# A graph network kernel: scatters before powers, block 0 read in four columns, ten early units

## The edit

GpSimd's order changes in the last round (scatters before the base step with its power) and in round 0 (all four gathers first, and no casts of `we2`). VectorE makes the casts of two chunks of `we2` in their place. Layer one of round 0 uses four PSUM banks, with ScalarE's first activations ahead of its second ones. The zeros for block 0 are written in round 1 instead of round 0. Block 0 is read in four columns with a semaphore each. ScalarE splits late messages before its base step. PLAIN goes from 11 to 10 and PROMPT from 8 to 7, and the late units start 3.6 ticks apart instead of 4. Only the declarations of semaphore names are left out here.

```diff
@@ -51,14 +51,18 @@
     RING = 4
     HALF_TIME = J * ROUNDS
     SECOND = HALF_TIME
-    PLAIN, PROMPT = 11, 8
+    PLAIN, PROMPT = 10, 7
     EARLY = {"load": 0, "stats": 3, "second": 4, "var": 5, "pow": 6, "shift": 7, "norm": 8, "late": 9, "store": 10}
     LATE = {"stats": 7, "second": 8, "third": 9, "var": 9, "pow": 9, "shift": 10, "norm": 11, "late": 12, "store": 11}
     FIRST_LATE = SECOND - 6
+
+    def late_offset(u):
+        return 18 * (u - PLAIN) // 5
+
     STEP_TICK = [{step: 4 + 3 * u + n for step, n in EARLY.items()} if u < PLAIN else
-                 {step: FIRST_LATE + J * (u - PLAIN) + n for step, n in LATE.items()} for u in range(UNITS)]
+                 {step: FIRST_LATE + late_offset(u) + n for step, n in LATE.items()} for u in range(UNITS)]
     for u in range(PLAIN, UNITS):
-        STEP_TICK[u]["load"] = SECOND + (J * (u - PLAIN) - 6 if u > PLAIN + 2 else 2 * (u - PLAIN))
+        STEP_TICK[u]["load"] = SECOND + (late_offset(u) - 6 if u > PLAIN + 3 else 2 * (u - PLAIN))
     assert STEP_TICK[PROMPT - 1]["store"] < HALF_TIME - J
 
 
@@ -173,7 +177,7 @@
             "sorted_low_ready sorted_ready far_added own_ready shift_mm next_ready before_ready store_index_ready "
             "attr_T_hi_ready attr_T_lo_ready h_mm h_hi_ready h_silu h_lo_ready ef_mm msg_ready "
             "base_added base_mean base_square base_stats base_aggr base_var_ready base_rstd_ready base_shift_ready base_rows "
-            "zeros_set zeros_out late_hot_ready late_below late_index_ready late_high late_low late_out first_in wn1_low_pool "
+            "zeros_set zeros_out late_hot_ready late_below late_index_ready late_high late_low late_out wn1_low_pool "
             "mask_mm mask_copied same_T_mm same_T_ready same_out t_mm scan_done agg_hi_ready agg_lo_ready u_mm u_hi_ready u_silu u_lo_ready "
             "xs_biased y_mm z_ready out_mean out_square out_stats out_aggr out_var_ready out_rstd_ready out_shift_ready out_rows"
         ).split()}
@@ -184,6 +188,7 @@
         mask_in = [sem(f"mask_in{b}") for b in range(2)]
         msgs_in = [sem(f"msgs_in{b}") for b in range(2)]
         base_in = [sem(f"base_in{b}") for b in range(RING)]
+        first_in = [sem(f"first_in{c}") for c in range(C)]
         we2_in = [sem(f"we2_in{c}") for c in range(C)]
         base_plain = [sem(f"base_plain{b}") for b in range(RING)]
         base_stored = [sem(f"base_stored{b}") for b in range(RING)]
@@ -279,6 +284,9 @@
         def mask_bank(m):
             return s_bank[3 if m == 1 else 2]
 
+        def h_bank(m, c):
+            return s_bank[c] if m == 0 and c >= 2 else y_bank[c % 2]
+
         def hi_T_bank():
             return s_bank[0][0:HI, 0:256].bitcast(BF16).rearrange("p (k e) -> p k e", k=J)[:, :, 0:RP]
 
@@ -298,8 +306,10 @@
 
             def load_msgs(m):
                 if m == 0:
-                    sp.dma_start(msgs[:, 0, :, :], msg_rows[0:M, :].rearrange("(k p) h -> p k h", p=P)
-                                 ).then_inc(s["first_in"], 16)
+                    for c in range(C):
+                        w = slice(P * c, P * c + P)
+                        sp.dma_start(msgs[:, 0, :, w], msg_rows[0:M, w].rearrange("(k p) h -> p k h", p=P)
+                                     ).then_inc(first_in[c], 16)
                     return
                 if m >= 2:
                     sp.wait_ge(s["t_mm"], C * (m - 1))
@@ -360,14 +370,16 @@
             sp.dma_start(wn2_raw, wn2.rearrange("(c p) n -> p c n", p=P)).then_inc(s["wn2_in"], 16)
             sp.dma_start(bn2_row[:, :], bn2.rearrange("(o h) -> o h", o=1).broadcast_to([P, H])
                          ).then_inc(s["bn2_in"], 16)
-            sp.wait_ge(s["zeros_set"], 1)
-            zeros = squares[:, 0:2, :].rearrange("p a h -> p (a h)").bitcast(F32)
-            sp.dma_start(msg_rows[0:M, :].rearrange("(k p) h -> p k h", p=P),
-                         zeros.unsqueeze(1).broadcast_to([P, J, H])).then_inc(s["zeros_out"], 16)
             for m in range(ROUNDS):
                 for j in range(J):
                     if j == 1 and m + 2 < ROUNDS:
                         load_attr(m + 2)
+                    if m == 1 and j == 1:
+                        sp.wait_ge(s["zeros_set"], 1)
+                        sp.wait_ge(s["msg_ready"], J)
+                        zeros = squares[:, 0:2, :].rearrange("p a h -> p (a h)").bitcast(F32)
+                        sp.dma_start(msg_rows[0:M, :].rearrange("(k p) h -> p k h", p=P),
+                                     zeros.unsqueeze(1).broadcast_to([P, J, H])).then_inc(s["zeros_out"], 16)
                     if m == ROUNDS - 3 and j == 1:
                         sp.wait_ge(s["pos_ready"], ROUNDS)
                         sp.dma_start(wn1_raw, wn1.rearrange("(c p) n -> p c n", p=P)).then_inc(s["wn1_in"], 16)
@@ -377,7 +389,7 @@
             for b in range(4):
                 sp.wait_ge(msg_out[b], messages_out(b))
             load_msgs(0)
-            sp.wait_ge(s["first_in"], 16)
+            sp.wait_ge(first_in[C - 1], 16)
             base_step(SECOND)
             store_plain(PROMPT)
             sp.wait_ge(s["late_out"], 16 * LATE_TILES)
@@ -436,11 +448,7 @@
                     ).then_inc(rows_in[xd_slot(m)], 16)
 
             pool.wait_ge(s["dst_in"], 16)
-            gather_dst(0, range(1))
-            for c in range(2, C):
-                pool.wait_ge(we2_in[c], 16)
-                nc.gpsimd.tensor_copy(we2_hi[:, c, :], we2_raw[:, c, :]).then_inc(s["we_hi_pool"], 1)
-            gather_dst(0, range(1, J))
+            gather_dst(0)
             for t in (take_next, wrap_next, take_prev, wrap_prev):
                 const(nc.gpsimd.memset(t[:, :], 0.0))
             const(nc.gpsimd.memset(pad_far[:, :], float(FAR)))
@@ -514,9 +522,12 @@
             for m in range(ROUNDS):
                 for j in range(J):
                     tick = tick_of(m, j)
-                    base_step(tick)
+                    if m < ROUNDS - 1:
+                        base_step(tick)
                     for n in range(sent_by(tick - 1), sent_by(tick)):
                         scatter_msg(n // J, n % J)
+                    if m == ROUNDS - 1:
+                        base_step(tick)
                     if m == ROUNDS - 2 and 0 < j <= C // 2:
                         pool.wait_ge(s["wn1_high"], j)
                         nc.gpsimd.tensor_tensor(wn1_lo[:, j - 1, :], wn1_raw[:, j - 1, :],
@@ -597,17 +608,24 @@
                 nc.scalar.activation(attr_T_hi[:, 0:EW], attr[:, m % 2, :], ACT.Copy
                                      ).then_inc(s["attr_T_hi_ready"], 1)
 
-            def hidden(m, c):
+            def hidden_high(m, c):
                 n = C * m + c
                 act.wait_ge(s["h_mm"], n + 1)
                 if c == 0:
                     need(act, "ef_mm", J * (m - 1))
+                nc.scalar.activation(act_hi[:, m % 2, c, 0:EW], h_bank(m, c)[:, 0:EW], ACT.Silu,
+                                     bias=be1_col[:, c:c + 1]).then_inc(s["h_hi_ready"], 1)
+
+            def hidden_silu(m, c):
+                n = C * m + c
                 need(act, "h_lo_ready", n - 1)
-                bank = y_bank[c % 2]
-                nc.scalar.activation(act_hi[:, m % 2, c, 0:EW], bank[:, 0:EW], ACT.Silu, bias=be1_col[:, c:c + 1]
-                                     ).then_inc(s["h_hi_ready"], 1)
-                nc.scalar.activation(silu[:, n % 2, 0:EW], bank[:, 0:EW], ACT.Silu, bias=be1_col[:, c:c + 1]
+                nc.scalar.activation(silu[:, n % 2, 0:EW], h_bank(m, c)[:, 0:EW], ACT.Silu, bias=be1_col[:, c:c + 1]
                                      ).then_inc(s["h_silu"], 1)
+
+            def hidden(m, c):
+                need(act, "h_lo_ready", C * m + c - 1)
+                hidden_high(m, c)
+                hidden_silu(m, c)
 
 
 
@@ -688,10 +706,10 @@
                 act.wait_ge(we2_in[c], 16)
                 nc.scalar.activation(we2_hi[:, c, :], we2_raw[:, c, :], ACT.Copy).then_inc(s["we_hi"], 1)
             act.wait_ge(s["be1_in"], 16)
-            hidden(0, 0)
-            hidden(0, 1)
-            hidden(0, 2)
-            hidden(0, 3)
+            for c in range(C):
+                hidden_high(0, c)
+            for c in range(C):
+                hidden_silu(0, c)
             act.wait_ge(s["be2_in"], 16)
             nc.scalar.activation(be2_hi.bitcast(F32R), be2_row[:, :], ACT.Copy).then_inc(s["be2_high"], 1)
             act.wait_ge(s["bn1_in"], 16)
@@ -725,6 +743,8 @@
                     hidden(m + 1, 3)
                 if sort_slot(m, 2) is not None:
                     after_sort_slot(sort_slot(m, 2))
+                if m == ROUNDS - 1:
+                    split_late(0)
                 base_step(tick_of(m, 2))
                 put_be2(tick_of(m + 1, 0))
                 if m == 0:
@@ -732,17 +752,16 @@
                     for c in range(C):
                         nc.scalar.activation(wn2_hi[:, c, :], wn2_raw[:, c, :], ACT.Copy).then_inc(s["wn2_high"], 1)
```

(22 more changed lines are left out.)

## The program it belongs to

```python
edge_feature = silu(edge_rbf @ We1 + be1) @ We2 + be2       # 5000 x 512
msg = edge_feature * x[col]                                 # col = dst
agg = segment_sum(msg, row, num_segments=N_NODES)           # row = src
h = x + (silu(agg @ Wn1 + bn1) @ Wn2 + bn2)
out = layernorm(x + h)                                      # over the 512 features
```

## Where the time went without the edit

| | before |
|---|---|
| median of 3 runs | 459.53 us (456.98 to 460.82) |
| profiled execution | 459.57 us, its span 457.8 us |
| PE busy | 422.9 us, 92% |
| DVE busy | 361.8 us, 79% |
| ACT busy | 306.3 us, 67% |
| POOL busy | 284.6 us, 62% |
| chain that ended last | PE 63%, DVE 11%, POOL 8%, DMA 7%, issue 6% |
| mean granted TensorE clock | 0.973 |

### Profiler output for the unedited kernel

One profiled execution on the slowest core, in us unless ns is written; L12 is line 12 of the kernel. 1 busy time (PEld: TensorE's weight loads), 2 busy tenths in 40 slices (PEclk: granted clock), 3 DMA queues, 4 the chain that ended last, 5 costly groups with the idle time before them and its releaser, 6 DMA issues.

```text
span 457.8 us, 6540 instructions
## 1 busy us (share of the span) xinstructions
PE 422.9 (92%) x2078; PEld 341.9 (75%) x2078; DVE 361.8 (79%) x857; ACT 306.3 (67%) x561; POOL 284.6 (62%) x262
## 2 busy tenths in 40 slices
PE   7997999999999899389999999999999999999960
PEld 5775888888887677277788888888888888878850
DVE  4994688988999999635969797988979796968470
ACT  6563557988878889416395868777686868685720
POOL 5986357888888875671027575757574747462661
PEclk9998999999999999879999999999999999999995
DMA  6495757899999998597459958484746443211110
GB/s 209 131 330 166 170 186 211 226 315 319 291 312 291 372 302 291 171 306 298 138 172 357 333 171 277 144 280 146 271 150 225 135 162 118 101 62 67 49 75 37
DMA packets 45704, 95.79 MB, mean 209 GB/s; under 512 B 16721, under 2 KB 19025, under 8 KB 42854
## 3 DMA queue, kind: packets, MB, share of 16 engines
q1 hardware_dynamic: 18228, 50.85, 32.6%
q0 software_dynamic: 27024, 44.51, 31.1%
q10 hardware_dynamic: 418, 0.02, 0.1%
HBM read 59.00 MB, written 42.02 MB: 221 GB/s over the span
## 4 chain that ended last, share of the span: by engine, by line
PE 63%; DVE 11%; POOL 8%; DMA 7%; issue 6%; ACT 2%; SPq 0%; POOLq 0%; DVEq 0%; ACTq 0%
PE y_bank L1031 7%; PE y_bank L1036 7%; PE y_bank L1032 7%; PE z_bank L1069 5%; PE z_bank L1064 5%; PE z_bank L1065 5%; PE s_bank L1005 3%; PE z_bank L837 3%; PE z_bank L845 3%; PE z_bank L839 3%; DMA rows<-in_x,dst_int 3%; POOL rows L433 3%; PE s_bank L1064 2%; PE s_bank L1065 2%; PE s_bank L1069 2%
## 5 line engine op out<-in xcount | busy, mean ns | idle before, releaser
L1111 DVE TENSOR_TENSOR act_lo<-silu,act_hi 128x500 fp32r<-128x500 f32 (+2 forms) x80 | 53.5, 681 | 45.1 <-ACT silu L766 36.9
L837 PE MATMUL z_bank<-we_lo,act_hi 128*125 128x512 f32 x160 | 65.6, 410 | 3.6 <-ACT z_bank L617 3.5
L754 ACT ACTIVATE act_hi<-agg_T 128x512 fp32r<-128x512 f32 (+1 forms) x40 | 24.9, 623 | 61.3 <-DVE agg_T L1442 60.7
L433 POOL DMA_INDIRECT rows<-in_x,dst_int x40 | 54.7, 1367 | 16.5 <-issue 11.0
L666 ACT ACTIVATE base<-base,base_shift,base_rstd 128x512 f32<-128x512 f32 (+1 forms) x79 | 60.0, 813 | 5.3 <-DVE base_shift L1232 5.3
L839 PE MATMUL z_bank<-we_hi,act_hi 128*125 128x512 f32 x160 | 63.3, 396 | 0.0
L475 POOL DMA_INDIRECT msg_rows<-rows,pos_int x37 | 48.5, 1310 | 21.3 <-issue 19.6
L502 POOL TENSOR_TENSOR base_rstd<-base_var,minus_half 128x4 f32<-128x4 f32 x20 | 25.7, 1286 | 56.9 <-DVE base_var L1227 56.7
L1031 PE MATMUL y_bank<-act_hi,wn_lo 128*128 128x512 f32 (+1 forms) x152 | 59.3, 390 | 0.4 <-ACT silu L766 0.4
L1032 PE MATMUL y_bank<-act_hi,wn_hi 128*128 128x512 f32 (+1 forms) x152 | 59.0, 388 | 0.0
L492 POOL DMA_INDIRECT rows<-in_x,own_index x40 | 41.7, 1043 | 18.0 <-issue 10.7
(11 more groups left out here) (212 smaller groups left out, 1056.2 us busy)
## 6 DMA issues: line engine op xcount, KB each, us to landing
base<-in_x SPq DMA_DIRECT2D x19, 1024.0 KB, 8.6
out_rows<-base SPq DMA_DIRECT2D x11, 1024.0 KB, 8.4
msgs<-msg_rows SPq DMA_DIRECT2D x9, 1024.0 KB, 8.1
attr<-in_edge_attr SPq DMA_DIRECT2D x10, 250.0 KB, 10.3
base<-in_L_gnn_We SPq DMA_DIRECT2D x4, 256.0 KB, 5.1
base<-in_L_gnn_Wn SPq DMA_DIRECT2D x1, 1024.0 KB, 5.6
msg_rows<-squares SPq DMA_DIRECT2D x1, 1024.0 KB, 10.6
msgs<-in_L_gnn_Wn SPq DMA_DIRECT2D x1, 1024.0 KB, 13.1
```

The lines of the kernel that those rows point to most:

```text
L433: pool.indirect_dma_start(out=rows[0:RP, xd_slot(m), j, :], out_offset=None, in_=x, in_offset=bass.IndirectOffsetOnAxis(ap=dst_int[:, J * ...
L837: pe.matmul(bank, hi[:, k, :], we2_lo[:, k, :], start=(k == 0 and not seeded), stop=False, skip_group_check=seeded)
L1111: nc.vector.tensor_tensor(target, whole, high.bitcast(F32), ALU.subtract).then_inc(s[name], 1)
```

## Timing with the edit

The kernel now needs 2.6% more time.

The change made the kernel slower: 471.62 us (469.13 to 473.12) against 459.55 us for the kernel before, measured beside it, a ratio of 1.0264 (95% interval 1.0202 to 1.0327). The profiled execution took 473.12 us, its span is 471.0 us; before, the span was 457.8 us.

What follows compares the result with a forecast made beforehand. Half time was taken to decide, through a chain of waits on GpSimd; TensorE was full in the second half. From 459.5 us, less 8 at half time and 2 at the start, plus 1 of loss: about 450.5 us, range 444 to 457.

Steps and rivals of the forecast that it cites:

- 1 us of loss in the second half: Second half: ten late units instead of nine, 3.6 ticks apart, put more on VectorE; 1 us of loss.
- The other side: Second half: shifted late steps delay TensorE about 1.5 us in each of eight blocks, giving 461.5 us; slower had chance 0.05.
- Half time, 8 us: Message pass end and block 0's read: most of TensorE's 8.51 us idle goes, transposes may regain more; 8 us gain.
- the last plain scatter goes 3.6 us sooner: Half time: without the power in front, the scatter can go at about 179.2, some 3.6 us sooner.
- the first of four columns: Half time: block 0's first column lands about 3 to 4 us after the read begins, near 188 or 189.
- the transposes: Half time: block 0's transposes, slowed to 1.11 us for four after the idle, may regain about 1 us.
- The start, 2 us: First messages: round 1's gather is issued earlier, without the zeros' transfer beside it; VectorE's extra casts take some back; 2 us gain.

Runs made afterwards that it cites:

- half-time parts alone: Kernel before plus only scatters before powers in the last round, block 0 in four columns, late messages split earlier: 456.99 us, ratio 0.9947.

## Afterwards

### Why the prediction was wrong

**The main cause.** The prediction was a gain of 9 us; the measured outcome is a loss of 12 us. The loss comes from the new schedule of the late plain units (side work in the second half: 512 rows each are loaded, normed and stored), 3.6 ticks apart instead of 4; a block of the second half is 4 ticks. With that schedule put back alone and all else of the change kept, the kernel took 453.6 us against 471.6 us, so the schedule costs 18.0 us. At 4 ticks every step of a unit stood at the same place of each block, in gaps where TensorE didn't wait: six block periods in a row were 23.86 us. At 3.6 ticks the steps move through the block, and the periods became 24.6 to 32.4 us after the first. In the nine periods between the first block and the last TensorE did the same matmuls, but stood for 16.9 us instead of 0.9.

**The step that failed: 1 us of loss in the second half.** The prediction set the added steps against busy shares: VectorE had 52.52 of 60 us of work and TensorE 60.00. It saw that steps would fall at changing places of a block, and priced all of this at 1 us; it didn't look for what stands ahead of TensorE's operands in each queue. VectorE had room, and it didn't help. In the slow kernel VectorE was busy for only 42.51 us of the same stretch and TensorE for 51.03. A share tells whether an engine has time, not when. What the order does is seen in block 3: ScalarE's squares and norms ahead of a silu made TensorE wait 2.54 us, and a power that GpSimd reached behind four stores and four gathers held VectorE for 5.89 us and TensorE for 3.35. With nine units 4 ticks apart, moving all but the first by two ticks within the block cost 8.8 us without any added work (462.4 against 453.6 us). The tenth unit isn't needed for the loss: nine units at 3.6 ticks took 475.3 us, more than ten.

**The other side was named, and priced too low.** The prediction's strongest way to a slow kernel was just this one: the shifted steps delay TensorE by 1.5 us in each of eight blocks, 12 us in all, which would eat the whole gain and give 461.5 us. The mechanism was right. The nine periods grew by 21.9 us, 2.4 us each. A kernel slower by over 1% got a chance of 0.05. That was far too little where TensorE stood for only 0.9 of 211.5 us before, so that nearly any delay of its operands is lost time.

**Half time, 8 us.** The prediction counted three terms: the last plain scatter goes 3.6 us sooner without GpSimd's power in front of it, the first of four columns is there 3 to 4 us after the read's start instead of 7.32, and the transposes, slow behind the long idle time, may regain about 1 us. The half-time parts alone took 456.99 us against 459.33, a gain of 2.3 us. All three came short.

The scatter began only 2.4 us sooner, since its message itself came 1.1 us later, and it landed no sooner: its time to landing grew from 5.67 to 8.18 us. Two things go with that growth. First, GpSimd's own instruction took 2.77 us instead of 1.54, as it now begins together with a product of 1.75 us on VectorE. Second, other transfers were under way. In the whole change, where the last unit's load and store, 1 MB each, had been issued over 14 us before the scatter, it took 7.05 us to landing; with the new schedule of units alone, so with the power still in front and a GpSimd instruction of 1.25 us, it took 5.48 us. In the four kernels where a load and a store had been issued 5 to 6 us before, it took 8.2 to 9.2 us. Neither the product nor the traffic was moved by itself, so that these two are the cause isn't shown.

The first column came 3.3 us after the read's start in the whole change, but 4.9 us with the half-time parts alone and 6.4 us with the late stores moved. In the whole change the second column wasn't there when TensorE came back for it: 2.33 us more of waiting. The Trainium skill ("Perfetto Trace Analysis", section "DMA Optimizations") says of split transfers that some may start sooner, and that the whole may finish sooner if the engines for it are mostly idle. The trace agrees with the first half: with the half-time parts alone the first column was there after 4.88 us, and TensorE's wait fell from 8.51 to 5.56 us.

The transposes regained nothing: the first four took 1.09 us against 1.11, and with the half-time parts alone the granted clock was 0.50, the level of 1.2 GHz, for 5.8 us from 193.8 on; before, it was 0.50 to 0.55 for 5.1 us from 195.9 on.

**The start, 2 us: right in kind, too small.** VectorE's wait of 3.09 us for the gather of round 1 is gone, and so is TensorE's 2.60 us behind it; the first message of that round starts 3.0 us sooner. All parts but the schedule gain 6.0 us and half time 2.3 us of it, so about 3.7 us are left for the start; that is a difference of two runs, not a run of its own. The trace points the same way: with the schedule put back, the message of the last plain scatter begins 4.6 us sooner than before (173.76 against 178.33).

**Where the gain went.** Without the schedule the other parts gain 6.0 us. In the profiled execution of the whole change 4.4 us of a gain were left when layer three of block 0 began, the first block of the second half, against 8.4 us with the schedule put back. VectorE lost 5.19 us there to an early unit's load. That wait isn't part of what the change does: the kernel with the late units' stores two ticks later has the same first half, shows no such wait and reaches that place 8.8 us sooner than the kernel before. The nine periods then lost 21.9 us, and 4.3 us less pass after the last instruction.

### What to carry to other kernels

Where side work is interleaved with a periodic main loop on in-order engines, its period is part of the schedule: keep it at a whole number of loop iterations and choose the places with care (two ticks elsewhere cost 8.8 us here), or retune every place. Read the room for such work from the waits around its place, not from the busy share. Before counting an earlier transfer as gained, look at what else the transfer engines carry and what the other engines do then: an earlier start may not be an earlier landing.

### What the runs showed that was not expected

- At half time, a scatter issued 2.4 us sooner landed 0.15 us later (188.61 against 188.46). GpSimd's instruction for it took 2.77 us instead of 1.54, beside a product of 1.75 us on VectorE, in all six kernels with that order.
- Ten late units at 3.6 ticks were 3.6 us faster than nine (471.62 against 475.25 us), and in the whole change the stretch from the last block's layer three to the end was 4.3 us shorter than before. That isn't work: up to the end of the last instruction both take 24.9 us. Behind it the span goes on for 9.7 us in the five kernels with nine late units and for 5.4 to 5.8 us in the three with ten. Why stays open.
- In block 3 of the whole change TensorE stood 2.54 us up to 290.42 and 3.35 us up to 300.23. Behind the second stall its matmuls came every 0.43 us, and every 0.23 us again from 303.3 on. The granted clock behind the first stall and behind the second (third number from the right):

```profile
290.40:292.40 2.00, 1.98 (x9) 1.63 (x10) 1.54 (x4) 2.00 (x4) 1.51 (x2) 1.00 0.24 91
...
300.20:303.20 3.00, 2.97 (x7) 2.39 (x8) 3.00 (x5) 1.85 (x4) 0.84 (x1) 0.52 1.01 343
303.20:306.00 2.80, 2.80 (x18) 2.36 (x18) 1.96 (x4) 0.24 (x1) 1.95 (x2) 1.00 0.84 319
```

It was full behind the first stall. Behind the second its mean was 0.52 in 3 us, near the lower level of 1.2 GHz, and then full again, so this idle stretch is paid twice, in waiting and in slower matmuls behind it.
